# First cross attention: softmax sums from a column of ones, and copies moved from VectorE to ScalarE

## The edit

Each head's 32 columns of values have a free column behind the 8 in use. It is set to one, so the product with the exponentials yields their sum as a ninth row of each head. ScalarE copies that output out of M into `oA` in SBUF. One product of `oA` with a constant matrix, `sum_row`, puts each head's sum on all 32 rows of that head, in T. VectorE takes the reciprocal of these 128x512 elements and multiplies `oA` by it. The accumulator, the small reciprocal, GpSimd's widening, the four turning products and the spreading copy are gone. ScalarE also does every second copy of turned exponentials. The last product and the addition come one step later, and the loop has one step more.

```diff
@@ constants
+    put("sum_row", part[:, None] == 32 * (part[None, :] // 32) + HD)
@@ buffers
-        self.recip, self.rwide = turned_qk[:, 0, :], turned_qk[:, 1, :]
+        self.recip, self.oA = turned_qk[:, 0, :], turned_qk[:, 1, :]
@@ TensorE
-                    def spread_reciprocals(st, stage, t):
...
-                        for j in range(4):
-                            last = nc.tensor.matmul(bank[:, j * P:(j + 1) * P],
-                                                    st.rwide[:, j * P:(j + 1) * P], ident, start=True, stop=True)
+                    def spread_sums(st, t):
+
+                        pe.wait_ge(*st.M.emptied(("A o", t)))
+                        product(st, ("A r", t), [(c("sum_row"), st.oA)], ring=st.T)
...
-                        for i in range(NA + 5):
-                            if i >= USE and (i - USE) % 4 == 3:
-                                spread_reciprocals(st, "A", (i - USE) // 4)
+                        for i in range(NA + 6):
...
-                            if 4 + USE <= i < NA + 4 and i % 4 == USE % 4:
-                                t = (i - 4 - USE) // 4
-                                pe.wait_ge(*M.emptied(("A o", t)))
+                            if i >= 4 + USE and (i - USE) % 4 == 0:
+                                spread_sums(st, (i - 4 - USE) // 4)
+                            if i >= 5 + USE and (i - USE) % 4 == 1:
+                                t = (i - 5 - USE) // 4
+                                pe.wait_ge(*st.normalized.done(("A", t)))
@@ ScalarE
+                            if i >= 4 + USE and (i - USE) % 4 == 0:
+                                t = (i - 4 - USE) // 4
+                                act.wait_ge(*M.filled(("A o", t)))
+                                if t:
+                                    act.wait_ge(*st.normalized.done(("A", t - 1)))
+                                nc.scalar.activation(st.oA, M.bank(("A o", t)), ACT.Copy).then_inc(M.empty(("A o", t)), 1)
+                            if TURN <= i < NA + TURN and (i - TURN) % 2:
+                                turned_out(("A p", i - TURN), i - TURN, rows=CTX)
...
-                                    last = nc.scalar.activation(row, row, ACT.Exp, bias=st.nm[:, i % 2, n:n + 1],
-                                                                accum_out=st.sums_of[:, t % 2, 4 * g + n:4 * g + n + 1])
+                                    last = nc.scalar.activation(row, row, ACT.Exp, bias=st.nm[:, i % 2, n:n + 1])
@@ VectorE
-                            v.tensor_copy(st.recip, made((stage + " r", t), T)).then_inc(T.empty((stage + " r", t)), 1)
...
+                        def normalize(t):
+
                             if t:
-                                dve.wait_ge(*T.filled((stage + " wo", t - 1)))
-                            v.tensor_tensor(st.oP.rearrange("p j q -> p (j q)"), M.bank((stage + " o", t)), st.recip, ALU.mult
-                                            ).then_inc(M.empty((stage + " o", t)), 1)
+                                dve.wait_ge(*st.normalized.done(("A", t - 1)))
+                            key = ("A r", t)
+                            v.reciprocal(st.recip, made(key, T)).then_inc(T.empty(key), 1)
+                            dve.wait_ge(*T.emptied(key))
+                            dve.wait_ge(*M.emptied(("A o", t)))
+                            if t:
+                                dve.wait_ge(*T.filled(("A wo", t - 1)))
+                            v.tensor_tensor(st.oP.rearrange("p j q -> p (j q)"), st.oA, st.recip, ALU.mult).then_inc(st.normalized.sem, 1)
...
+                        v.memset(st.vA[0:CTX, :, HD:HD + 1], 1.0)
...
-                            if i >= 4 + USE and i % 4 == USE % 4:
-                                normalize("A", (i - 4 - USE) // 4)
-                            if i >= USE and (i - USE) % 4 == 3:
-                                spread_out("A", (i - USE) // 4)
-                            if TURN <= i < NA + TURN:
+                            if i >= 5 + USE and (i - USE) % 4 == 1:
+                                normalize((i - 5 - USE) // 4)
+                            if TURN <= i < NA + TURN and (i - TURN) % 2 == 0:
@@ GpSimd
-                            if 4 <= i <= NA and i % 4 == 0:
-                                widen("A", (i - 1) // 4)
```

More of the change, by code:

```diff
@@ L59 @@
 CONSTS = [("ident", P), ("nident", P), ("headmask", HEADS), ("ind", HEADS), ("nind", HEADS), ("local", 2 * P),
-          ("causal", P), ("pick", 2), ("earlier", P), ("ones", P),
+          ("causal", P), ("pick", 2), ("earlier", P), ("ones", P), ("sum_row", P),
           ("first_slot", EXPERTS), ("block_no", BLOCKS), ("block_at", TOKENS // P), ("upto", EXPERTS * EXPERTS), ("token", TILES),
@@ L252, in __init__ @@
         self.nm = sb("nm" + s, [P, 2, 4])
-        self.sums_of = sb("sums_of" + s, [P, 2, HEADS])
-        self.rsum = sb("rsum" + s, [P, HEADS])
         self.rsumD = sb("rsumD" + s, [P, TILES, HEADS])
@@ L282, in __init__ @@
         AD = [("A", t) for t in range(TILES)]
-        self.reciprocals = marks("reciprocals", AD)
-        self.widened = marks("widened", AD)
+        self.normalized = marks("normalized", AD)
         self.prepared = marks("prepared", ["A kv"])
@@ L686, in tile @@
                         return buf[:, t * P:(t + 1) * P]
-                    def spread_reciprocals(st, stage, t):
[L690 to L693, removed]
-                        for j in range(4):
-                            last = nc.tensor.matmul(bank[:, j * P:(j + 1) * P],
-                                                    st.rwide[:, j * P:(j + 1) * P], ident, start=True, stop=True)
-                        last.then_inc(st.T.fill(key), 1)
+                    def spread_sums(st, t):
+                        pe.wait_ge(*st.M.emptied(("A o", t)))
+                        product(st, ("A r", t), [(c("sum_row"), st.oA)], ring=st.T)
                     def stream_program(st):
@@ L1061, in stream_program @@
                         yield "A q"
-                        for i in range(NA + 5):
+                        for i in range(NA + 6):
+                            if i >= 4 + USE and (i - USE) % 4 == 0:
[6 more added lines that the diff above has]
+                                turned_out(("A p", i - TURN), i - TURN, rows=CTX)
                             if i < NA:
-                                t, g = divmod(i, 4)
                                 act.wait_ge(*st.maxima.done(("A", i)))
@@ L1279, in add_tokens @@
                             v.tensor_tensor(stream[:], src, stream[:], ALU.add).then_inc(M.empty(key), 1)
-                        def reciprocals(stage, t, u):
-                            dve.wait_ge(*st.exps.done((stage, u)))
+                        def normalize(t):
                             if t:
-                                dve.wait_ge(*st.widened.done((stage, t - 1)))
-                            v.reciprocal(st.rsum[:], st.sums_of[:, t % 2, :]).then_inc(st.reciprocals.sem, 1)
-                        def spread_out(stage, t):
-                            if t:
-                                dve.wait_ge(*M.emptied((stage + " o", t - 1)))
-                            v.tensor_copy(st.recip, made((stage + " r", t), T)).then_inc(T.empty((stage + " r", t)), 1)
[L1294 to L1298, removed]
-                                dve.wait_ge(*T.filled((stage + " wo", t - 1)))
-                            v.tensor_tensor(st.oP.rearrange("p j q -> p (j q)"), M.bank((stage + " o", t)), st.recip, ALU.mult
-                                            ).then_inc(M.empty((stage + " o", t)), 1)
+                                dve.wait_ge(*st.normalized.done(("A", t - 1)))
[3 more added lines that the diff above has]
+                            dve.wait_ge(*M.emptied(("A o", t)))
+                            if t:
+                                dve.wait_ge(*T.filled(("A wo", t - 1)))
+                            v.tensor_tensor(st.oP.rearrange("p j q -> p (j q)"), st.oA, st.recip, ALU.mult).then_inc(st.normalized.sem, 1)
                         def add_tile(key, stream, t):
@@ L1325, in stream_program @@
                         dve.wait_ge(*st.mask_scaled.done("A"))
-                        for i in range(NA + 5):
-                            if i >= 5 + USE and (i - USE) % 4 == 1:
-                                t = (i - 5 - USE) // 4
+                        for i in range(NA + 6):
+                            if i >= 6 + USE and (i - USE) % 4 == 2:
+                                t = (i - 6 - USE) // 4
                                 if t == 0:
@@ L1354, in stream_program @@
                                 v.tensor_scalar(nm[:, k, :], mx[:, k, :], -1.0, None, ALU.mult).then_inc(st.maxima.sem, 1)
-                            if 4 <= i <= NA and i % 4 == 0:
-                                reciprocals("A", (i - 1) // 4, i - 1)
                             yield ("A", i)
@@ L1668, in rsqrt @@
```

## The program it belongs to

```python
x = x + _L0_xattn_ref(_layernorm(x, axis=-1), ctx_1024, ctx_1024, mask, Wq, bq, Wk, bk, Wv, bv, Wo, bo)

def _L0_xattn_ref(q, k, v, mask, ...):        # H = 16 heads, HD = 8
    qh, kh, vh = (_split_heads(a @ W + b) for each of q, k, v)
    scores = einsum('bhqd,bhkd->bhqk', qh, kh) / sqrt(HD) + mask * NEG
    weights = softmax(scores, axis=-1)
    out = einsum('bhqk,bhkd->bhqd', weights, vh)
    return out.transpose(0, 2, 1, 3).reshape(...) @ Wo + bo
```

## The kernel as it stood

| | us |
|---|---|
| Median of 3 runs | 1342.45 (1341.6 to 1344.34) |
| Profiled execution, its own time | 1343.7 |
| Span of its profile | 1342.0 |
| TensorE matmuls busy | 1030.0 (77%) |
| VectorE busy | 768.4 (57%) |
| ScalarE busy | 530.1 (40%) |
| GpSimd busy | 453.1 (34%) |

### Profiler output for the unedited kernel

The page is one execution under the profiler, slowest core; times in us unless marked ns, Lnnn a source line. Parts: engine busy times, 40 slices in busy tenths (PEclk is TensorE's granted clock), DMA queues, the critical chain, the costliest instruction groups (busy, mean ns, idle before and its releaser), DMA issues. The chain is left out here.

```text
span 1342.0 us, 22270 instructions
## 1 busy us (share of the span) xinstructions
PE 1030.0 (77%) x7903; PEld 651.9 (49%) x7903; DVE 768.4 (57%) x2308; ACT 530.1 (40%) x1482; POOL 453.1 (34%) x577
## 2 busy tenths in 40 slices
PE   4886878788887778962886887788888688971994
PEld 2553555456544433351653565456653333341894
DVE  6877853784344593264776863685343595253343
ACT  1753563465211104711762564366311102720673
POOL 6115521660230102435214631452130201425584
PEclk9998898999878787975998898899888797985898
DMA  5000100300001000025000100210000100013223
GB/s 199 2 2 16 33 9 1 95 17 10 3 16 56 8 1 1 1 74 206 9 10 16 33 9 1 79 33 9 1 19 0 63 1 0 2 66 99 56 66 112
DMA packets 26704, 48.18 MB, mean 36 GB/s; under 512 B 6605, under 2 KB 18001, under 8 KB 25184
## 3 DMA queue, kind: packets, MB, share of 16 engines
q1 hardware_dynamic: 24064, 42.48, 10.2%
q0 software_dynamic: 2528, 4.24, 1.0%
HBM read 31.72 MB, written 8.51 MB: 30 GB/s over the span
## 5 line engine op out<-in xcount | busy, mean ns | idle before, releaser
L671 PE MATMUL ps<-place,hT 128*128 128x512 f32 x224 | 126.4, 692 | 27.6 <-DVE normal L1383 25.8
L1667 POOL TENSOR_SCALAR small<-mv 128x4 f32<-128x4 f32 x32 | 7.3, 229 | 335.7 <-DVE mv L1262 335.7
L1718 POOL TENSOR_TENSOR rn<-rn,mhalf 128x8 f32<-128x8 f32 x64 | 112.3, 1755 | 5.3
L1068 ACT ACTIVATE probs<-probs,nm 128x77 f32<-128x77 f32 x256 | 88.5, 347 | 60.6 <-DVE nm L1354 60.3
L662 PE MATMUL ps<-cs,probs 128*77 128x128 f32 (+1 forms) x512 | 79.1, 290 | 31.2 <-ACT probs L1096 20.2
L1550 DVE TENSOR_REDUCE region<-ps 128x2 f32<-128x768 f32 (+3 forms) x88 | 92.0, 1120 | 11.8 <-PE ps L947 11.8
L662 PEld LDWEIGHTS ps<-cs,probs 128*77 128x77 f32 (+1 forms) x512 | 64.4, 153 | 58.1 <-ACT probs L1096 25.1
L1217 ACT ACTIVATE probs<-ps 128x1024 f32<-128x1024 f32 (+3 forms) x44 | 28.4, 706 | 141.2 <-PE ps L970 141.2
L671 PEld LDWEIGHTS ps<-place,hT 128*128 128x128 f32 x224 | 43.2, 217 | 82.2 <-DVE normal L1383 47.3
L1562 DVE COPY region<-ps 64x512 f32<-64x512 f32 x32 | 22.0, 689 | 97.4 <-PE ps L983 96.9
L970 PE MATMUL ps<-region 32*128 32x128 f32 (+3 forms) x512 | 74.6, 521 | 2.8 <-DVE region L1552 2.8
(11 more groups left out here) (268 smaller groups left out, 2468.1 us busy)
## 6 DMA issues: line engine op xcount, KB each, us to landing
region<-region SPq DMA_DIRECT2D x56, 130.0 KB, 2.3
place<-weights SPq DMA_DIRECT2D x4, 1668.0 KB, 11.4
region<-down_in SPq DMA_DIRECT2D x2, 2064.0 KB, 8.6
place<-constants SPq DMA_DIRECT2D x2, 2048.0 KB, 7.8
place<-up_in SPq DMA_DIRECT2D x2, 2048.0 KB, 8.0
region<-rows SPq DMA_DIRECT2D x39, 65.0 KB, 1.9
region<-routed SPq DMA_DIRECT2D x8, 256.0 KB, 4.7
wt<-weights SPq DMA_DIRECT2D x2, 640.0 KB, 5.9
```

Of the source, the lines that this page charges most:

```text
L671: last = nc.tensor.matmul(bank[0:rows, 0:cols], lhsT, rhs, start=(i == 0), stop=(i == len(terms) - 1))
L1068: last = nc.scalar.activation(row, row, ACT.Exp, bias=st.nm[:, i % 2, n:n + 1], accum_out=st.sums_of[:, t % 2, 4 * g + n:4 * g + n + 1])
L1718: g.tensor_tensor(rn, rn, mhalf[:, 0:8], ALU.pow).then_inc(st.norms.sem, 1)
```

## Measured

The edit cost 4.2% of the run time.

The changed kernel took 1400.51 us, median of 4 runs (1399.14 to 1405.13), against 1343.39 us for the kernel before in the same session. The ratio is 1.0425, 95% interval 1.0388 to 1.0462: 57 us slower.

The account below looks back on a forecast made before the run. TensorE and VectorE taking turns were taken to bound the first attention; about 1 us more in three tiles and 7 us in the last gave about 10 us per round, 20 over two: 1362 us, range 1344 to 1384.

Parts of the forecast that it names:

- The length of the reciprocal: First cross attention, VectorE: 3.1 us for 512 elements per partition, at some 5.8 ns for each further element.
- The sum of VectorE's work: First cross attention: 6.2 us added for 4.6 removed, VectorE from about 15.5 to 17.1 us per tile pair.
- the credit: VectorE's removed work per tile pair: spreading copies 1.38 us, small reciprocals 0.50, half the copies of turned exponentials 2.71.
- the slack: First cross attention: VectorE busy 15.79 of 20 us; about 15.5 us of work in a 19.6 us period.
- The wait for the held bank: The reciprocal reads the only bank for turned values; TensorE's next turn of that stream waits until it ends.
- The last tile: End of each round: no other work under it; two reciprocals and a ScalarE copy push it out some 7 us.
- the others: Three tiles of each round: steady period 20.5 to 21 us, about 1 us more.
- The handoffs through ScalarE: ScalarE takes the moved copies easily; its copy ahead of the reciprocals counted only within the last tile's 7 us.
- The other side: Reciprocal streams like the copy, 0.69 us; each tile pair loses 1.5 to 2 us, kernel 1329 us; faster: chance 0.09.

## Afterwards

### Why the prediction was wrong

It forecast slower, 1362 us with a range of 1344 to 1384; the kernel took 1400.51 us against 1343.39. **The cause is the length of one VectorE operation.** The reciprocal of 128x512 elements takes 3.354 us where the spreading copy of the same shape took 0.691 us, 16 times in the kernel. With the reciprocal replaced by a plain copy and all else of the change kept, the kernel took 1351.83 us (ratio to the kernel before 1.0040, 1.0005 to 1.0075). With nothing of the change but the reciprocal in place of the copy in the old kernel, it took 1401.33 us (1.0408, 1.0331 to 1.0486), as long as the changed one. The direction was forecast rightly, and so was the operation that costs; what it costs was not.

- **The length of the reciprocal was mis-sized slightly.** The prediction extended the step from 4 elements (179 ns) to 16 (248 ns), 5.8 ns for each element, and estimated 3.1 us for 512. It measured 3.354 us. From 16 to 512 elements that is (3354 - 248) / 496 = 6.3 ns each. Page "VectorE: DVE Perf Modes" of the Trainium skill, section "Walkthrough: the 8-slice pipeline in each mode", says that the reciprocal runs as an iterative division with a repeat count of 8. The trace agrees that it is slow beside a copy, 3.354 against 0.691 us. Eight cycles for each element at that page's 0.96 GHz would be an estimate of 8.3 ns per element and 4.3 us in all, and there the measured 6.3 ns and 3.35 us decide.

- **The sum of VectorE's work was the step that failed.** The prediction set 4.6 us of removed work per tile of both streams against 6.2 us of added work, and let the period of 19.6 us grow by about 1 us. Measured, the reciprocals of the first stream started 24.8 and then 26.9 us apart. Neither the credit nor the slack was there.

```profile
53.38 3.35 DVE L1283 RECIPROCAL turned_qk<-ps 128x512 f32<-128x512 f32 x1
...
78.18 3.36 DVE L1283 RECIPROCAL turned_qk<-ps 128x512 f32<-128x512 f32 x1
...
105.07 3.36 DVE L1283 RECIPROCAL turned_qk<-ps 128x512 f32<-128x512 f32 x1
```

  The credit: with a plain copy in place of the reciprocal VectorE was busy 12.2 of 20 us instead of 15.8, and the kernel gained nothing (1351.83 us, against 1346.27 us for the kernel before in that session). With ScalarE's output copy earlier as well, one tile of both streams ran at the full granted clock: VectorE was busy 13.0 us instead of 15.4, and the period was 19.55 us, as in the kernel before (19.57). Giving the 32 moved copies back to VectorE left the changed kernel at 1402.42 us. The slack: in the old schedule the 16 longer operations, 42.6 us of added duration, cost about 55 us. There TensorE waited 0.42 us for the bank behind the short copy and 3.09 us behind the reciprocal, the whole of the added 2.67 us. VectorE's idle time is time in which it waits for TensorE's turns (8.5 us in 47 to 87 us of the kernel before), and the next turn waits for VectorE. So an operation put between the two delays both, while work taken from VectorE leaves TensorE's part as it was.

- **The wait for the held bank was seen, but is not a cause of its own.** The prediction said that TensorE's next turn waits for the reciprocal, and it does (2.02 us at 81.69 us). But it priced only VectorE's sum, and not this wait. The bank itself is not what matters: with the sums first copied out of the bank and the reciprocal done in SBUF, the kernel took 1410.27 us (1.0481, 1.0451 to 1.0511). VectorE did its instructions in the program's order, and TensorE then waited for the copy of turned exponentials behind the reciprocal: 8.6 us in 47 to 87 us, where it had waited 5.7 us for the reciprocal.

- **The last tile was about right, the others were not.** The prediction gave it 7 us and each of the other three 1 us. Between the last additions of tiles the change cost 8.5, 5.9, 6.6 and 5.1 us. Measured against the kernel with a plain copy for the reciprocal, the reciprocals cost 4.8, 4.7, 6.5 and 6.6 us of this, about the 5.3 us of two longer operations in every tile. The rest of the change added 3.7 us in the first tile and gave 1.5 us back in the last.

- **The handoffs through ScalarE were hardly in the sum and are small.** TensorE waits for ScalarE's copy of the outputs six times in the kernel, 10.3 us in all. With that copy put ahead of the other stream's exponentials the changed kernel took 1405.22 us (1.0433, 1.0362 to 1.0505), no better. With the reciprocal replaced by a plain copy, all else of the change costs 0.4% (0.2% with the output copy ahead as well). Which part of it costs that, and what the copies moved to ScalarE have to do with it, was not separated.

- **The other side, as the prediction put it, was wrong too.** It said that a reciprocal as fast as the copy would give 1329 us. With a plain copy in the reciprocal's place, which is that case, the kernel took 1351.83 us, and 1348.72 us with the output copy earlier as well.

- **TensorE's clock.** The prediction had no term for it. The granted clock is the share of its full 2.4 GHz that TensorE was given. In the first attention of round one it was 1.00 (79 us) before, 0.87 (105 us) after, and 0.85 (106 us) with the long operation alone in the old schedule: part of the stretch at the lower of its two levels, 1.2 GHz. In the changed kernel TensorE was busy only 3.35 of the 8 us from 80 to 88 us, in which it waited for VectorE's reciprocals, and from 88 to 92 us the granted clock was 0.61. Where it is low TensorE's own steps take longer: the eight products with the output weights took 1.13 us at 83.19 us (granted clock 1.00 from 82 to 86 us) and 2.08 us at 126.23 us (0.50 from 126 to 129 us), and 397 ns per instruction on average in the stage, against 283 before. The period of 24.8 us had a granted clock of 0.93 and TensorE busy 17.8 us; that of 26.9 us had 0.87 and 19.3 us. This fits the added cost being above the 42.6 us of duration (52 to 55 us). How much is the clock and how much is waiting was not separated.

The average per instruction comes from the groups of TensorE instructions in the stage; the kernel before, 28 to 107 us:

```profile
L671 PE MATMUL ps<-wt,hT 128*128 128x128 f32 x64 | 8.8, 283 | 3.4 <-DVE probsT L1341 2.3 <-DVE hT L1300 1.1
```

and the kernel after, 28 to 133 us:

```profile
L668 PE MATMUL ps<-wt,hT 128*128 128x128 f32 x64 | 14.4, 397 | 7.5 <-DVE hT L1288 5.3 <-DVE probsT L1327 2.2
```

The same eight products at the full granted clock, and then the tail of round one in the kernel after, which shows the two reciprocals in a row, with TensorE idle under them:

```profile
83.19 1.13 PE L668 MATMUL ps<-wt,hT 128*128 128x128 f32 x8 [0.52 <-DVE probsT L1327]
```

```profile
122.09 3.36 DVE L1283 RECIPROCAL turned_qk<-ps 128x512 f32<-128x512 f32 x1 [3.59 <-PE ps L668]
125.48 0.69 DVE L1288 TENSOR_TENSOR hT<-turned_qk 128x512 f32<-128x512 f32 x1
126.09 3.35 DVE L1283 RECIPROCAL turned_qk<-ps 128x512 f32<-128x512 f32 x1
...
126.23 2.08 PE L668 MATMUL ps<-wt,hT 128*128 128x128 f32 x8 [3.39 <-DVE hT L1288]
```

### What to carry to other kernels

Take a reciprocal where the data is narrow and widen it afterwards: on VectorE, 16 elements took 248 ns and a copy of 512 took 691 ns, together far less than the 3354 ns for a reciprocal of 512. When two engines hand work back and forth through single buffers and both look 80% busy, do not count idle time as slack: here a longer operation on VectorE cost its whole length or more, and a lighter load on VectorE gained nothing while TensorE's part stayed. When you forecast, add to the loop what grows, and do not subtract from it what merely leaves one of its engines. Then look at which wait the operation ends, and price that wait.

### What the runs showed of the hardware

The reciprocal on VectorE costs about 6.3 ns for each further element of a partition (from 128x16, 248 ns, to 128x512). For 128x512 it takes the same time whether it reads PSUM (3354 ns) or SBUF (3353 ns), where a copy of the same shape out of PSUM takes 691 ns. The group of the variant that works in SBUF:

```profile
L1285 DVE RECIPROCAL turned_qk<-turned_qk 128x512 f32<-128x512 f32 x16 | 53.6, 3353 | 0.6
```

Unexpected was the size beyond duration: 42.6 us of longer VectorE operations cost about 55 us in the old schedule, where the granted clock of TensorE over the stage in round one went from 1.00 to 0.85.
